# Experts' gated rows added to tokens' rows by scatters in HBM, experts later and farther apart, and a fold of maxima in halves

**Trace summary.** One profiled execution on the slowest core, in us unless ns is written; L12 is line 12 of the kernel. 1 busy time (PEld: TensorE's weight loads), 2 busy tenths in 40 slices (PEclk: granted clock), 3 DMA queues, 4 the chain that ended last, 5 costly groups with the idle time before them and its releaser, 6 DMA issues.

```text
span 1126.2 us, 23751 instructions
## 1 busy us (share of the span) xinstructions
PE 1010.4 (90%) x8871; PEld 689.8 (61%) x8871; DVE 942.7 (84%) x1753; ACT 653.9 (58%) x1049; POOL 634.1 (56%) x636
## 2 busy tenths in 40 slices
PE   4999987887899999999999999998989899989783
PEld 3775655565576766676666666765656565756562
DVE  5678468888989888888888888888999989999973
ACT  2334265545676666667676757565656666656550
POOL 0310488887545555464545464568666777767621
PEclk9999999999999999999999999999999999999995
DMA  9001233322434353444434343334344343444310
GB/s 256 1 1 34 61 99 97 90 73 74 132 81 129 92 137 94 116 108 111 118 95 119 90 132 84 104 100 110 94 108 99 103 124 101 111 115 116 87 43 19
DMA packets 83235, 108.69 MB, mean 97 GB/s; under 512 B 19983, under 2 KB 42509, under 8 KB 82992
## 3 DMA queue, kind: packets, MB, share of 16 engines
q1 hardware_dynamic: 79024, 101.63, 34.1%
q0 software_dynamic: 4096, 5.54, 2.0%
HBM read 33.67 MB, written 9.18 MB: 38 GB/s over the span
## 4 chain that ended last, share of the span: by engine, by line
PE 52%; DVE 24%; POOL 8%; issue 6%; SPq 4%; DMA 4%; ACT 2%; POOLq 0%; DVEq 0%; ACTq 0%
PE PS L512 15%; PE PS L706 13%; PE PS L735 12%; DVE F L1302 7%; POOL xe_d L1425 4%; DVE PS L1293 3%; PE PS L507 3%; SPq L453 3%; DMA G<-U 2%; PE PS L556 2%; PE PS L559 2%; PE PS L566 2%; DVE U L1260 2%; DVE SM L1316 1%; DVE U L1276 1%
## 5 line engine op out<-in xcount | busy, mean ns | idle before, releaser
L706 PE MATMUL PS<-Qt,Kt 64*128 64x256 f32 (+1 forms) x2560 | 300.6, 372 | 40.4 <-POOL Qt L1397 28.4
L706 PEld LDWEIGHTS PS<-Qt,Kt 64*128 64x128 f32 x2560 | 221.2, 187 | 117.8 <-issue 58.7
L877 ACT ACTIVATE U<-PS 128x1024 f32<-128x1024 f32 x192 | 190.1, 1018 | 39.3 <-PE PS L706 39.0
L873 ACT ACTIVATE U<-U 128x768 f32<-128x768 f32 x128 | 107.6, 841 | 158.9 <-DVE U L1260 158.6
L735 PE MATMUL PS<-U 128*64 128x256 f32 (+1 forms) x1792 | 192.8, 355 | 6.3 <-ACT U L888 6.3
L1394 POOL TENSOR_TENSOR U<-U,consts 128x512 f32<-128x512 f32 x96 | 122.4, 1275 | 122.9 <-DMA U<-U 122.8
L735 PEld LDWEIGHTS PS<-U 128*64 128x64 f32 x1792 | 120.3, 138 | 77.7 <-issue 31.7
L1260 DVE SCALAR_TENSOR_TENSOR U<-PS,U 128x768 f32<-128x768 f32 x128 | 120.2, 951 | 52.5 <-PE PS L706 44.8
L1293 DVE SCALAR_TENSOR_TENSOR PS<-U,ES,PS 128x512 f32<-128x512 f32 x192 | 144.6, 753 | 9.1
L1302 DVE TENSOR_REDUCE F<-G 128x512 f32<-128x2048 f32 x32 | 119.8, 3744 | 14.1 <-DMA G<-U 14.1
L1455 POOL TENSOR_TENSOR U<-U,SM 128x1024 f32<-128x1024 f32 x32 | 73.2, 2288 | 66.9 <-DVE SM L1334 66.9
(11 more groups left out here) (161 smaller groups left out, 1567.4 us busy)
## 6 DMA issues: line engine op xcount, KB each, us to landing
G<-U SPq DMA_DIRECT2D x512, 64.0 KB
U<-U SPq DMA_DIRECT2D x384, 64.0 KB
U<-H_d SPq DMA_DIRECT2D x32, 512.0 KB
Kt<-Kt SPq DMA_DIRECT2D x64, 128.0 KB, 2.4
U<-in_w SPq DMA_DIRECT2D x21, 256.0 KB, 3.0
acc<-in_x SPq DMA_DIRECT2D x4, 512.0 KB, 5.7
out<-acc SPq DMA_DIRECT2D x8, 256.0 KB, 2.8
xe_d<-U SPq DMA_DIRECT2D x3, 448.0 KB, 9.8
```

The source lines that it names most:

```text
L706: mm = te.matmul(bank[:, 256 * n:256 * n + 256 - lo], Kt[u % 2][(ki + hd) % 2][rows, 128 * j:128 * j + 128], Qt[p % 2][m // 2][rows, 256 * ...
L873: s.activation(a_, a_, ACT.Square).then_inc(a_sq, 1)
L877: s.activation(A[n % NA], PS[:, first:first + 1024], ACT.Square, scale=0.125, bias=GUARD).then_inc(a_sq, 1)
```

**Old kernel.**

- median of 3 runs: 1126.09 us (1122.72 to 1127.02)
- profiled execution, own time: 1127.93 us
- its span: 1126.2 us
- granted TensorE clock, mean: 0.972 of full
- TensorE busy: 1010.4 us, 90%
- VectorE busy: 942.7 us, 84%
- ScalarE busy: 653.9 us, 58%
- GpSimd busy: 634.1 us, 56%
- chain that ended last: TensorE 52%, VectorE 24% (the fold's line 7%), GpSimd 8%, issue 6%, the SP queue 4%, DMA 4%

**Reference program.**

```python
# x: 4 x 1024 tokens of 128, all float32; 16 query heads, 8 key/value heads of 64
xn = layernorm(x)
# attention: squared scores with a learned decay, causal
q, k, v = rope(xn @ Wq), rope(xn @ Wk), xn @ Wv              # each k, v serves 2 query heads
log_G = cumsum(log_sigmoid(6.906768 + xn @ Wg), axis=time)
logits = 2*log(abs(q.k / 8) + 1e-30) + log_G[t] - log_G[s]   # s <= t
m = max(logits);  a = exp(logits - m)
y = (a @ v) / (sum(a) + 1e-6)
attn = norm_per_head(y) * ln_w @ w_proj
# mixture of experts: 7 routed experts of 512, top 2, capacity 366 rows an expert; 1 shared
h = layernorm(xn) * g + b
gates, idx = softmax(top2(h @ Wr))
xe[e, pos] = h[token]                                        # rows past the capacity are dropped
ye = (silu(xe @ W1[e]) * (xe @ W3[e])) @ W2[e]
routed[token] += gate * ye[e, pos]                           # two terms a token
out = x + attn + routed + shared(h)
```

**Patch.** The row that is scattered to an expert's slot grows from 128 to 130 columns: the token's number (as bits) and its gate. ScalarE multiplies the expert's result by that gate as it leaves PSUM, and GpSimd sends it by an indirect DMA that adds into the token's row of a zeroed HBM tensor, three for each expert. At the end four loads bring these rows to SBUF (over the experts' tiles), and eight additions of 512 columns put them into the accumulator. The second half of the scatters waits until the first half has landed, since the gate column is overwritten between them. The experts run beside pairs 8, 10, 14, 16, 20, 22 and 26, the later scatters are 2.5 ticks apart for 1.5, and XE has two buffers. The fold is two maxima of halves in place of one reduction. The other tick tables are set anew.

```diff
-PAIRS, NA, NYG, BATCH = ((0, 1), (2, 3), (6, 7)), 4, 3, 2
+PAIRS, NA, BATCH, HS = ((0, 1), (2, 3), (6, 7)), 4, 2, 130
-FIRST_EXPERT, LAST_EXPERT, EARLY = 4, 16, 6
+EXPERT_PAIRS, EARLY = (8, 10, 14, 16, 20, 22, 26), 6
...
-SCATTER_AT = [3 * c / 2 for c in range(64 - EARLY)]
+SCATTER_AT = [5 * c / 2 for c in range(64 - EARLY)]
+GATES_AT = [SCATTER_AT[32 - EARLY] - 1]
...
-GATHER_AT = [396 + 11 * c // 3 for c in range(64)]
-ADD_AT = [n + 6 for n in GATHER_AT]
-STORE_AT = [max(ADD_AT[16 * b + 15], 20 * (8 * b + 7) + 52) + 6 for b in range(B)]
+LOAD_AT = [20 * EXPERT_PAIRS[-1] + 76 + b for b in range(B)]
+ADD_AT = [LOAD_AT[c // 2] + 14 + c % 2 for c in range(2 * B)]
+STORE_AT = [max(ADD_AT[2 * b + 1], 20 * (8 * b + 7) + 52) + 6 for b in range(B)]
...
-        XE, XET, YE = take(384), take(384), take(384)
+        XE = [take(3 * HS) for _ in range(2)]
+        XET, YE = take(384), take(384)
         GTe = take(1536)
+        YO = U[:, EXPERTS:EXPERTS + 4096]
...
+            sp.wait_ge(v_z, 3)
+            for i in range(4):
+                sy.dma_start(ye_z[:, 8 * i:8 * i + 8], G[:, 0:1024].rearrange("p (a c) -> p a c", c=128)).then_inc(s_zy, 16)
...
-                    ac.wait_ge(s_ye, 16 * e)
-                    s.activation(YE, P[BANK[job]][:, 0:384], ACT.Copy).then_inc(a_ye, 1)
+                    ac.wait_ge(s_ye, 48 * e)
+                    for q in range(3):
+                        gate = XE[e % 2][:, HS * q + 129:HS * q + 130]
+                        ye = s.activation(YE[:, 128 * q:128 * q + 128], P[BANK[job]][:, 128 * q:128 * q + 128], ACT.Copy,
+                                          scale=gate)
+                    ye.then_inc(a_ye, 1)
...
-                v.tensor_reduce(F[:, :], G[:, :].rearrange("p (j n) -> p n j", j=4), AX, ALU.max).then_inc(v_fold, 1)
+                v.tensor_tensor(G[:, 0:1024], G[:, 0:1024], G[:, 1024:2048], ALU.max).then_inc(v_fold, 1)
+                ve.wait_ge(v_fold, 2 * p + 1)
+                v.tensor_tensor(F[:, :], G[:, 0:512], G[:, 512:1024], ALU.max).then_inc(v_fold, 1)
...
+                elif kind == "gates":
+                    ve.wait_ge(v_gk, 1)
+                    ve.wait_ge(s_sc, 16 * 32)
+                    v.tensor_copy(hn_v[:, :, 129], gk[:, :]).then_inc(v_gk, 1)
                 elif kind == "add":
-                    k, c = p // 2, p // 2 + 32 * (p % 2)
-                    a_ = acc[:, 128 * k:128 * k + 128]
-                    ve.wait_ge(s_yg[p % NYG], 16 * (p // NYG + 1))
-                    ve.wait_ge(v_gk, 1)
+                    a_ = acc[:, 512 * p:512 * p + 512]
+                    ve.wait_ge(s_yo[p // 2], 16)
                     ve.wait_ge(v_cmb, p)
                     ve.wait_ge(v_wp, projected)
-                    v.scalar_tensor_tensor(a_, YG[:, 128 * (p % NYG):128 * (p % NYG) + 128], gk[:, c:c + 1], a_, ALU.mult,
-                                           ALU.add).then_inc(v_cmb, 1)
+                    v.tensor_tensor(a_, a_, YO[:, 512 * p:512 * p + 512], ALU.add).then_inc(v_cmb, 1)
...
+                po.wait_ge(v_gk, c // 32 + 1)
+                g.indirect_dma_start(xe_d[:, :], bass.IndirectOffsetOnAxis(ap=idx_s[:, c:c + 1], axis=0), hn_v[:, k], None,
+                                     bounds_check=NE * SLOT - 1, oob_is_err=False).then_inc(s_sc, 16)
+
+            def combine(e, q):
+
+                token = XE[e % 2][:, HS * q + 128:HS * q + 129].bitcast(u32)
+                po.wait_ge(s_zy, 64)
+                po.wait_ge(s_xe, 16 * (e + 1))
+                po.wait_ge(s_ye, 48 * e)
+                po.wait_ge(a_ye, e + 1)
+                g.indirect_dma_start(ye_d[:, :], bass.IndirectOffsetOnAxis(ap=token, axis=0), YE[:, 128 * q:128 * q + 128],
+                                     None, bounds_check=128 * NBLK - 1, oob_is_err=False,
+                                     compute_op=ALU.add).then_inc(s_ye, 16)
...
-                    g.indirect_dma_start(YG[:, 128 * (p % NYG):128 * (p % NYG) + 128], None, ye_d[:, :],
-                                         bass.IndirectOffsetOnAxis(ap=idx_g[:, c:c + 1], axis=0)).then_inc(s_yg[p % NYG], 16)
+                    combine(*job_of(kind, p, i)[1:])
```

More of the change, by code:

```diff
@@ L24 @@
 C_ID, C_UT, C_US, C_ONE, C_H, C_IM8, C_I384, C_COS, C_SIN = 0, 128, 256, 384, 512, 576, 584, 592, 1616
-NCONST = 2640
-PAIRS, NA, NYG, BATCH = ((0, 1), (2, 3), (6, 7)), 4, 3, 2
+C_TOK, NCONST = 2640, 2672
+PAIRS, NA, BATCH, HS = ((0, 1), (2, 3), (6, 7)), 4, 2, 130
 T0 = 200
@@ L54 @@
               ("q", 232.63, 8.35, 0, 2, 1)]
-PE_AT = [(27.52, "max", 0), (17.96, "y", 0), (27.43, "y", 1), (45.63, "fin", 0), (47.46, "fin", 1), (49.29, "wp", 0),
[3 rows of a table removed]
[L59 to L71, removed]
@@ L72 @@
-POOL_AT = [(-2.86, "select", 0), (-2.38, "select", 1), (2.09, "select", 2), (12.11, "select", 3), (-1.46, "vs", 1),
-           (5.91, "vs", 2), (6.33, "vs", 3), (32.42, "n1", 0), (37.18, "n2", 0), (-15.34, "k", 0), (-7.37, "k", 1),
-           (-6.96, "q", 0), (-2.67, "q", 1)]
-SCATTER_AT = [3 * c / 2 for c in range(64 - EARLY)]
-SP_FIRST = [("row", 0), ("swapk", 0), ("swapq", 0), ("swapk", 1), ("keys", 0), ("swapq", 1), ("keys", 1)]
-SP_AT = [(9.48, "rows", 0), (18.68, "rows", 1), (20.93, "rows", 2), (26.92, "rows", 3), (-17, "swapk", 0),
-         (-11.46, "swapk", 1), (-2.13, "swapq", 0), (-0.3, "swapq", 1), (-6.87, "keys", 0), (4.28, "keys", 1),
-         (-9.42, "row", 0), (21.72, "weights", 0), (26.99, "weights", 1), (67.19, "result", 0)]
@@ L80 @@
-GATHER_AT = [396 + 11 * c // 3 for c in range(64)]
-ADD_AT = [n + 6 for n in GATHER_AT]
-STORE_AT = [max(ADD_AT[16 * b + 15], 20 * (8 * b + 7) + 52) + 6 for b in range(B)]
+PE_AT = [(27.84, "max", 0), (18.79, "y", 0), (27.82, "y", 1), (44.03, "fin", 0), (45.99, "fin", 1), (51.86, "wp", 0),
[3 rows of a table added]
+ACT_AT = [(10.35, "nt", 0), (24.36, "nt", 1), (1.58, "square", 0), (3.05, "square", 1), (4.9, "square", 2),
+          (4.97, "square", 3), (6.64, "square", 4), (9.5, "square", 5), (11.39, "square", 6), (11.75, "square", 7),
+          (12.69, "square", 8), (13.26, "square", 9), (-8.9, "decay", 0), (-8.85, "decay", 1), (-3.56, "decay", 2),
+          (6.22, "decay", 3), (14.87, "y", 0), (25.8, "y", 1), (45.33, "fin", 0), (45.48, "fin", 1),
[3 rows of a table added]
@@ new lines @@
+DVE_AT = [(26.09, "fold", 0), (26.65, "max", 0), (-0.54, "scale", 0), (1.3, "scale", 1), (10.31, "scale", 4),
+          (12.98, "scale", 6), (2.74, "top", 0), (6.41, "top", 2), (11.21, "top", 3), (11.85, "top", 5),
+          (15.64, "top", 7), (16.01, "top", 8), (17.4, "top", 9), (51.81, "wp", 0), (52.04, "wp", 1),
+          (28.95, "sum", 0), (33.92, "var", 0), (33.94, "root", 0), (34.88, "root", 1), (35.35, "root", 2),
+          (47.64, "up", 4), (51.84, "up", 5), (53.97, "up", 6), (54.03, "up", 7), (-22.75, "k", 0), (-18.43, "k", 1),
+          (-15.66, "q", 0), (-8.74, "q", 1)]
@@ new lines @@
+POOL_AT = [(69.53, "combine", 0), (70.21, "combine", 1), (85.89, "combine", 2), (-1.48, "select", 0),
+           (-1.29, "select", 1), (6.71, "select", 2), (11.82, "select", 3), (8.2, "vs", 1), (9.96, "vs", 2),
+           (12.49, "vs", 3), (31.25, "n1", 0), (39.16, "n2", 0), (-15.15, "k", 0), (-7.39, "k", 1), (-6.68, "q", 0),
+           (-0.83, "q", 1)]
+SCATTER_AT = [5 * c / 2 for c in range(64 - EARLY)]
+GATES_AT = [SCATTER_AT[32 - EARLY] - 1]
+SP_FIRST = [("row", 0), ("swapk", 0), ("swapq", 0), ("swapk", 1), ("keys", 0), ("swapq", 1), ("keys", 1)]
@@ new lines @@
+SP_AT = [(0.87, "rows", 0), (6.46, "rows", 1), (11.7, "rows", 2), (14.25, "rows", 3), (-33.04, "swapk", 0),
+         (-25.04, "swapk", 1), (-17.39, "swapq", 0), (-13.57, "swapq", 1), (-15.54, "keys", 0), (-11.88, "keys", 1),
+         (-17.46, "row", 0), (12.25, "weights", 0), (21.13, "weights", 1)]
+LOAD_AT = [20 * EXPERT_PAIRS[-1] + 76 + b for b in range(B)]
+ADD_AT = [LOAD_AT[c // 2] + 14 + c % 2 for c in range(2 * B)]
+STORE_AT = [max(ADD_AT[2 * b + 1], 20 * (8 * b + 7) + 52) + 6 for b in range(B)]
@@ L118, in wanted @@
         return p % 2 == 1
-    if kind in ("xe", "up", "down", "weights", "result"):
-        return p % 2 == 0 and FIRST_EXPERT <= p <= LAST_EXPERT
+    if kind in ("xe", "up", "down", "weights", "combine"):
+        return p in EXPERT_PAIRS
     if kind in ("q", "swapq", "row"):
@@ L142, in job_of @@
         return kind, p // 2, i
-    if kind in ("xe", "up", "down", "weights", "result"):
-        return kind, (p - FIRST_EXPERT) // 2, i
+    if kind in ("xe", "up", "down", "weights", "combine"):
+        return kind, EXPERT_PAIRS.index(p), i
     return kind, p, i
@@ L191, in block_program @@
     v, s, te, g, sy = nc.vector, nc.scalar, nc.tensor, nc.gpsimd, nc.sync
-    xe_d = nc.dram_tensor("xe_d", (NE * SLOT, C), f32, kind="Internal").ap()
-    ye_d = nc.dram_tensor("ye_d", (NE * SLOT, C), f32, kind="Internal").ap()
+    xe_d = nc.dram_tensor("xe_d", (NE * SLOT, HS), f32, kind="Internal").ap()
+    ye_d = nc.dram_tensor("ye_d", (NBLK * 128, C), f32, kind="Internal").ap()
```

(97 more changed lines are left out.)

**Estimate beforehand.** TensorE and VectorE were taken to share the limit, with the saving bounded by TensorE's idle time. From 1126 us it took 24 (late stretch), 9 (first pairs) and 3 (tail), giving 1090 us, range 1074 to 1112.

**Outcome.** Change in run time: -2.7%.

The changed kernel takes 1095.15 us (median of 4 runs, 1089.33 to 1097.77) against 1125.49 us before (1122.72 to 1127.02): a ratio of 0.9726 with a 95% interval of 0.9682 to 0.977. The forecast was 1090 us with a range of 1074 to 1112. The profiled execution took 1095.8 us, with a span of 1093.7.

The account below looks back on a forecast made before the run.

Parts of the forecast that it names:

- a bound by TensorE's idle time: Whole kernel: TensorE's own work stays, so the saving cannot exceed the time TensorE idles.
- the shorter fold: Every pair: two maxima take an estimated 2.1 to 2.9 us for 3744 ns, saving VectorE 28 to 53 us in all.
- The step that failed: From 300 to 700 us: TensorE, busy 388.51 of 400 us or 97.1%, is the bound there.
- The late stretch: From 700 to 1060 us: 326.60 us of late work run at 97.1% take 336 us instead of 360, saving 24 us.
- The experts' later places: They only move some of TensorE's work past 700 us, where it idled; no separate size given.
- The first pairs: From 180 to 300 us: TensorE idles 20 us beside busy GpSimd; scatters 2.5 ticks apart give perhaps 9 back.
- The small terms: Tail saves about 3 us; zeroing and final loads add a few microseconds of wait at most, counted in the range.
- The tail after the last fold: End of the kernel: it loses two shortened folds and late additions, about 3 us.
- The zeroing of the HBM rows: Zeroing 2 MB, with the final loads, adds wait of a few microseconds at most, counted in the range.
- The final loads: With the zeroing of 2 MB, they add wait of a few microseconds at most, counted in the range.
- the stall in every pair: In-order waits on queue and GpSimd delay the maxima's collection some 1.5 us a pair, giving about 1138 us; slower 0.05.
- the accumulating one: On GpSimd: 21 scatters of results are gained, of about 1 us each.

**Why the prediction was nearly right, and where it was not.**

The change made the kernel faster, 1095.15 us for the 1090 forecast, and the forecast of a bound by TensorE's idle time held in size: the profile shows TensorE idle for 115.8 us before and 88.9 us after. Those 26.9 us and 5.6 us of shorter matmul time make the 32.5 us between the two spans. The path to the number was wrong in part. Here each row adds one part of the change to the row above; what a part is worth depends on the parts above it:

| kernel | us | idle of TensorE, start to fold 4 | fold 4 to 21 | fold 21 to 31 | after fold 31 |
|---|---|---|---|---|---|
| before | 1125.37 | 43.1 | 18.3 | 35.4 | 18.9 |
| fold in two halves | 1106.96 | 44.7 | 6.1 | 28.6 | 17.2 |
| new tick tables | 1129.54 | 47.7 | 19.0 | 31.5 | 17.3 |
| scatters of results for gathers | 1108.43 | 50.0 | 19.9 | 14.7 | 17.2 |
| experts at later pairs | 1107.58 | 49.4 | 17.2 | 18.3 | 17.2 |
| scatters to experts farther apart (the changed kernel) | 1095.15 | 32.8 | 21.3 | 17.6 | 17.2 |

(Times are medians, and the changed kernel ran beside a kernel before of 1125.49 us; idle us are those of the profiled execution. One fold of maxima closes each of the 32 pairs of heads, and they are counted from 0. The tick tables set the order of jobs on each engine.)

**The main cause is the shorter fold.** It was forecast that VectorE would lose 0.9 to 1.6 us a pair by it; it lost 1.76 (3744 ns against 1263 + 718), as the maximum over 512 columns took 718 ns and not the 953 of the one it was estimated from. With the fold in halves put alone into the kernel before, that took 1106.96 us, a ratio of 0.9818, and so 18.4 of the 30.3 us. With the fold alone put back to one reduction, the changed kernel took 1142.61 us, a ratio of 1.0155: all the rest of the change without the fold is a loss. In the changed kernel the fold is worth about 48 us. TensorE's waits for it are 52.1 us there with one reduction and 18.9 with halves. That it counts for more there fits the new tables: with the fold in halves, VectorE waited 12.4 us for the collected maxima under the old tables and 31.8 under the new ones, so the fold starts later against the transposes that need it. This link is argued from the waits; no run moved the fold's place alone.

**The place of the fold's gain was wrong, and two terms left out of the sum cancelled.** The step that failed was: from 300 to 700 us TensorE is the bound at 97.1% busy, so the sum holds no gain there. The fold alone brought TensorE from 388.51 to 398.64 of 400 us in that stretch. The 17 pairs from fold 4 to fold 21 got 10.7 us shorter by it, and the last ten only 5.9. 97.1% was no ceiling. TensorE's wait for the fold, 35.9 us over the whole span, was in the list of waits before; it should have been read before "busy" was taken for "bound". The idle time of TensorE in the changed kernel shows nothing of this gain (21.3 us there, 18.3 before), as the new tables took it back: put beside the shorter fold, they made these 17 pairs 13.7 us longer, and the kernel 22.6 us. That the middle came out near the forecast of no gain is luck.

**The late stretch gained where it was forecast, but less.** Forecast were 24 us, from less work on VectorE and GpSimd. In the last ten pairs TensorE's idle time fell from 35.4 to 17.6 us, so by 17.8, with 18.9 us more matmul work in them. Both reasons show in its waits there, in the kernel before and then in the changed one (us in total, times, longest us): for the queries that GpSimd rotates, and for the fold.

```profile
PE PS L706 <- POOL Qt L1397: 17.3, 9, 4.5
PE PS L507 <- DVE F L1302: 12.6, 10, 2.1
```
```profile
PE PS L717 <- POOL Qt L1414: 7.3, 4, 4.8
PE PS L519 <- DVE F L1319: 2.1, 2, 1.8
```

The exchange of 64 gathers and additions for 21 scatters has a worth that hangs on the tables. Under the new ones it took the kernel from 1129.54 to 1108.43 us, all of it in the last ten pairs (289.9 to 262.8 us). Under the old ones it is worth about 0.5% (ratios of 0.9818 and 0.9766). The tables were swapped as a whole, so which entry costs the middle was not tried.

**The experts' later places, which were to fill idle time of TensorE, are worth nothing that shows.** At the old scatter spacing the kernel took 1107.58 us with the new places and 1108.43 with the old ones, whose interval is some 6 us to either side. They did not lessen the late idle time either: over the last ten pairs TensorE idled 18.2 of 290.5 us with the new places, and 14.8 of 262.8 with the old ones.

**The first pairs came near the forecast size by another path.** The step was: TensorE idles 20 us there beside a busy GpSimd, and wider spacing of the scatters gives 9 back. From fold 0 to fold 4 the idle time fell from 22.8 to 12.7 us. But only 7.6 us of it had been waits for the queries that GpSimd rotates, and in the changed kernel they are 9.3. What went are 6.3 us of waits for ScalarE and smaller ones: in the kernel with the fold in halves and the new tables, and nothing else changed, the waits for ScalarE are 1.1 us, but those for rotated queries are 19.9. The wider spacing then took these back: with the old spacing alone put back, they are 22.5 us, and the kernel takes 1107.58 us, 12.4 more. So GpSimd does hold up TensorE when the scatters stand close, but mostly under the new tables; the 9 us were right partly by luck.

**The small terms held.** The tail after the last fold fell by 2.2 us (3 forecast). The zeroing of the HBM rows shows no loss: the first fold starts at 169.2 us, against 171.9. The final loads may cost something. The queue issued them when the last scatter of results was done, and the maxima behind them came after:

```profile
1004.47 2.41 SPq L463 DMA_DIRECT2D G<-U  x4
1008.29 4.28 SPq L482 DMA_DIRECT2D U<-ye_d  x4
1012.66 4.64 SPq L463 DMA_DIRECT2D G<-U  x4
```

(Start and length in us on the queue, changed kernel.) The pair there took 33.3 us, with the pairs on either side at 27.2 and 26.1. That is an estimated 6 us at most, since other pairs of this kernel took up to 33.7 us, and it comes once; it is not the stall in every pair that was priced at 48 us as the way to a slower kernel. A cost of that kind does exist, in the tables: with the gathers, they raised VectorE's wait for the collected maxima and took the kernel from 1106.96 to 1129.54 us. The prediction looked for it in waits for scatters, and left the tables out of the sum.

What is not settled: which entries of the tables cost the middle, whether the old tables with the wider spacing would do as well, and the 5.6 us of shorter matmul time, for the same 8871 matmuls.

**What to carry to other kernels.**

A stretch where an engine is 97% busy can still gain from another engine. Ask the list of waits what the remaining idle time waits for, and how often: here 22 waits for a 3.7 us reduction, and making it 1.8 us shorter was worth 18 us. Where one in-order engine does both urgent and patient work, look at the spacing of the patient work: under the new tables, moving 64 scatters apart was worth 12 us, with every one still there. When a change comes with new tables of order, price the order as a term of its own, since its worth depends on what it orders: here it cost 22.6 us with the gathers, and with the scatters 0.7%, not clear of noise.

**What the runs showed of the hardware.**

The reduction over four values 512 columns apart took 3744 ns for 2048 inputs, 1.83 ns an input. In the same trace a reduction over neighbouring columns, of 1008 inputs, took 1193 ns, 1.18 ns an input. The two maxima of rows took 1263 ns for 1024 columns and 718 for 512. The Trainium skill advises expecting a tensor_reduce at the slowest of VectorE's rates, and considering another form for it on a hot path (VectorE: DVE Perf Modes, Rules for kernel authors). The trace agrees, with 1981 ns for the other form. The Trainium skill also says that SBUF is read in lines of 16 bytes and that an access which goes to a new line each time pays for it (SBUF — State Buffer, the section Door 1 on the port swizzle). The 1.83 against 1.18 ns fits that, but the two reductions also differ in their operation (a maximum, a sum) and in the number of results (512, 16), and no run here changed the step of the reads alone.

An accumulating scatter of 128 rows of 512 bytes to HBM held GpSimd for 1711 ns on average (1568 at the least), where a plain scatter of rows of 520 bytes took 1061. The prediction had counted the accumulating one as about 1 us. For 21 of them that is an estimated 14 us more of GpSimd's time than plain scatters would take, from these means; what it did to the kernel was not measured by itself.
